# A cross-attention and expert kernel: GpSimd's turn in another order, and keys and values stored under semaphores of their own

## The diff under test

GpSimd's turn c begins with the masks of chunk c+3; then come the ones column of chunk c+2, the copy of the values of chunk c+1 and last the copy of its keys. Value and key stores count on semaphores of their own. SyncE's turn c loads chunk c+3, stores the values of chunk c+2 and then the keys of chunk c+1. ScalarE and TensorE wait on the new counts; their operations and order stay.

```diff
-                    def keep(c, s):
-
+                    def keep_v(c, s):
+                        pool.wait_ge(v_ready, c + 1)
+                        pool.sem_inc(pool_passed, 1)
+                        nc.gpsimd.tensor_copy(v_last[:, :, :], vv[:, s, :, :]).then_inc(v_copied, 1)
+
+                    def keep_k(c, s):
                         pool.wait_ge(k_ready, c * 2 + 2)
                         pool.sem_inc(pool_passed, 1)
                         nc.gpsimd.tensor_copy(k_last[:, :, :].rearrange("p n k -> p (n k)"), k_out[:, s, :]
                                               ).then_inc(last_copied, 1)
-                        pool.wait_ge(v_ready, c + 1)
-                        pool.sem_inc(pool_passed, 1)
-                        nc.gpsimd.tensor_copy(v_last[:, :, :], vv[:, s, :, :]).then_inc(last_copied, 1)
...
                     def body(c, s):
 
-                        pool.wait_ge(kv_written[s], (c - s) * 16 + 48)
-                        pool.sem_inc(pool_passed, 1)
-                        pool.wait_ge(last_copied, c * 2 + 2)
-                        pool.sem_inc(pool_passed, 1)
-                        ones(s)
-                        keep(c + 1, 1 - s)
                         pool.wait_ge(k_in_psum, c * 2 + 4)
                         pool.sem_inc(pool_passed, 1)
                         prepare(c + 3, 1 - s, (c + s) * 24 + 96)
+                        pool.wait_ge(v_written[s], (c - s) * 8 + 32)
+                        pool.sem_inc(pool_passed, 1)
+                        pool.wait_ge(v_copied, c + 1)
+                        pool.sem_inc(pool_passed, 1)
+                        ones(s)
+                        keep_v(c + 1, 1 - s)
+                        keep_k(c + 1, 1 - s)
...
                         load_chunk(sp, c + 3, 1 - s)
-                        store(c + 1, 1 - s)
+                        store_v(c + 2, s)
+                        store_k(c + 1, 1 - s)
...
-                        act.wait_ge(kv_written[1 - s], (c + s) * 16 + 16)
+                        act.wait_ge(k_written[1 - s], (c + s) * 8 + 16)
                         act.sem_inc(act_passed, 1)
                         act.wait_ge(stage_sems[0]["s1_free"], c * 4 + S1_START)
                         act.sem_inc(act_passed, 1)
-                        act.wait_ge(last_copied, c * 2 + 2)
+                        act.wait_ge(last_copied, c + 1)
```

More of the change, by code:

```diff
@@ L131, in build @@
         k_dram = nc.dram_tensor("k_scratch", [NCE + 1, P, NP, KC], BF16).ap()
-        v_dram = nc.dram_tensor("v_scratch", [NCE + 1, KC, H * (DK + 1)], F32).ap()
+        v_dram = nc.dram_tensor("v_scratch", [NCE + 4, KC, H * (DK + 1)], F32).ap()
         c_dram = nc.dram_tensor("expert_weight_scratch", [NE, S], F32).ap()
@@ L340, in build @@
                 chunk_in = [sem(f"chunk_in{n}") for n in range(2)]
-                kv_written = [sem(f"kv_written{n}") for n in range(2)]
-                unmasked_ready, masked, ones_ready, less_ready, copied, last_copied, bias_in_ready = (
+                k_written = [sem(f"k_written{n}") for n in range(2)]
+                v_written = [sem(f"v_written{n}") for n in range(2)]
+                unmasked_ready, masked, ones_ready, less_ready, copied, last_copied, bias_in_ready, v_copied = (
                     sem(n) for n in ("unmasked_ready", "masked", "ones_ready", "less_ready", "copied", "last_copied",
-                                     "bias_in_ready"))
+                                     "bias_in_ready", "v_copied"))
                 k_in_psum, rest_in_psum, low_in_psum, v_in_psum = (
@@ L447, in _ @@
                     prepare(2, 0, 96)
+                    keep_v(0, 0)
                     pool.wait_ge(k_ready, 2)
@@ L450, in _ @@
                                           ).then_inc(copied, 1)
-                    keep(0, 0)
+                    keep_k(0, 0)
                     def body(c, s):
-                        pool.wait_ge(kv_written[s], (c - s) * 16 + 48)
-                        pool.sem_inc(pool_passed, 1)
-                        pool.wait_ge(last_copied, c * 2 + 2)
-                        pool.sem_inc(pool_passed, 1)
-                        ones(s)
-                        keep(c + 1, 1 - s)
                         pool.wait_ge(k_in_psum, c * 2 + 4)
@@ L495, in _ @@
                         load_chunk(sp, s, s)
-                        sp.sem_inc(kv_written[s], 16)
+                        sp.sem_inc(k_written[s], 16)
+                        sp.sem_inc(v_written[s], 16)
                     sp.wait_ge(ones_ready, 1)
@@ L505, in _, with store_v, store_k @@
                     sp.dma_start(q_all[:, :, 0:QB], q_dram[:, :, 0:QB]).then_inc(q_first_in, 16)
-                    def store(c, s):
+                    def store_v(c, s):
+                        sp.wait_ge(v_ready, c + 1)
+                        sp.sem_inc(sp_passed2, 1)
+                        sp.dma_start(v_dram[bass.ds(c, 1)].rearrange("c k n -> (c k) n"),
+                                     vv[:, s, :, :].rearrange("k h d -> k (h d)")).then_inc(v_written[s], 16)
+                    def store_k(c, s):
                         sp.wait_ge(k_ready, c * 2 + 2)
@@ L510, in store @@
                         sp.dma_start(k_dram[bass.ds(c, 1)].rearrange("c r p k -> (c r) (p k)"), k_out[:, s, :]
-                                     ).then_inc(kv_written[s], 16)
+                                     ).then_inc(k_written[s], 16)
+                    for c in range(2):
                         sp.wait_ge(v_ready, c + 1)
-                        sp.sem_inc(sp_passed2, 1)
-                        sp.dma_start(v_dram[bass.ds(c, 1)].rearrange("c k n -> (c k) n"),
-                                     vv[:, s, :, :].rearrange("k h d -> k (h d)")).then_inc(kv_written[s], 16)
+                        sp.dma_start(v_dram[c], vv[:, c, :, :].rearrange("k h d -> k (h d)")).then_inc(v_written[c], 16)
                     sp.wait_ge(k_ready, 2)
                     sp.dma_start(k_dram[0], k_out[:, 0, :].rearrange("p (n k) -> p n k", k=KC)
-                                 ).then_inc(kv_written[0], 16)
-                    sp.wait_ge(v_ready, 1)
-                    sp.dma_start(v_dram[0], vv[:, 0, :, :].rearrange("k h d -> k (h d)")).then_inc(kv_written[0], 16)
+                                 ).then_inc(k_written[0], 16)
                     sp.wait_ge(q_first_in, 16)
@@ L538, in _ @@
                     store_maxima(sp, 0, 0)
-                    for z, each, first in ((kv_written, 32, 16), (chunk_in, 48, 0)):
-                        more = 0 if z is kv_written else 2
+                    for z, each, first, more in ((k_written, 16, 16, 0), (v_written, 16, 16, 1), (chunk_in, 48, 0, 2)):
                         sp.wait_ge(z[0], (n + 1 + more) // 2 * each + first)
@@ L767, in _ @@
                     each_chunk(pe, m, body)
-                    pe.wait_ge(last_copied, m * 2 + 2)
+                    pe.wait_ge(last_copied, m + 1)
                     for g in range(NG):
```

## What the kernel has to compute

```python
q, k, v = _proj(query, Wq, bq), _proj(key, Wk, bk), _proj(value, Wv, bv)   # 16 heads of 8
scores = jnp.einsum('bhqd,bhkd->bhqk', q, k) / np.sqrt(DK)
scores = jnp.where(m == 0, jnp.float32(-1000000000.0), scores)
p = jax.nn.softmax(scores, axis=-1)
x = jnp.einsum('bhqk,bhkd->bhqd', p, v)
...
x = x + jnp.tanh(g_xattn[0]) * _L0_xattn_ref(_layernorm(x), ctx, ctx, mask, ...)
x = x + jnp.tanh(g_ffn[0]) * _L0_ffn_ref(_layernorm(x), ...)
```

## Baseline

| what | value |
|---|---|
| median of three runs | 813.25 us (812.91 to 815.93) |
| the profiled execution | 815.75 us, span 813.9 us |
| TensorE, VectorE, ScalarE, GpSimd busy | 651.3, 474.7, 390.5, 291.4 us |
| first stage: key stores of chunks 0, 1 and 9 issued at | 36.16, 46.82 and 138.45 us |
| from one key store to the next, chunks 6 to 9 | 10.96, 12.17 and 11.30 us |
| load of the queries 256 to 1,023 | 1,536 KB, issued at 38.64 us, 7.3 us to landing |
| SyncE's first load in the loop (chunk 3) | issued at 41.29 us |
| granted TensorE clock, 60 to 127 us | 0.69 to 0.84 of full speed |

### One profiled run, no edit

One profiled execution on the slowest core, in us unless ns is written; L12 is line 12 of the kernel. 1 busy time (PEld: TensorE's weight loads), 2 busy tenths in 40 slices (PEclk: granted clock), 3 DMA queues, 4 the chain that ended last, 5 costly groups with the idle time before them and its releaser, 6 DMA issues. The chain is left out here.

```text
span 813.9 us, 17005 instructions
## 1 busy us (share of the span) xinstructions
PE 651.3 (80%) x5276; PEld 401.0 (49%) x5276; DVE 474.7 (58%) x765; ACT 390.5 (48%) x913; POOL 291.4 (36%) x313
## 2 busy tenths in 40 slices
PE   3666666379979989977775598999998779999995
PEld 1444444134434434432223475555554757888884
DVE  5144345557858878760005767777776445666665
ACT  1232233146647757756771122556555135666663
POOL 3533344560000000000000446545544017888883
PEclk9587787579989989987998698899999958999999
DMA  5531111282123322312122000000000016555540
GB/s 114 138 120 29 45 45 40 67 185 87 58 62 97 106 61 78 98 31 60 55 73 49 16 1 0 1 1 1 1 2 0 2 29 228 176 176 177 176 141 26
DMA packets 49172, 58.09 MB, mean 71 GB/s; under 512 B 14727, under 2 KB 42963, under 8 KB 49123
## 3 DMA queue, kind: packets, MB, share of 16 engines
q1 hardware_dynamic: 46690, 53.95, 22.3%
q0 software_dynamic: 1952, 2.74, 1.7%
q10 hardware_dynamic: 480, 0.79, 0.4%
HBM read 51.30 MB, written 6.06 MB: 70 GB/s over the span
## 5 line engine op out<-in xcount | busy, mean ns | idle before, releaser
L274 DVE TENSOR_REDUCE mx<-ps 128x8 f32<-128x1008 f32 x160 | 189.5, 1205 | 116.8 <-PE ps L257 116.7
L995 ACT ACTIVATE probs<-ps 126x512 f32<-126x512 f32 x320 | 171.8, 595 | 110.5 <-PE ps L903 108.7
L912 PE MATMUL ps<-probs,v_two 126*9 126x256 f32 x1152 | 93.1, 396 | 12.5 <-ACT probs L995 12.4
L903 PE MATMUL ps<-q_all,k_two 64*126 64x256 bf16 x576 | 88.9, 304 | 13.1 <-DMA v_two<-v_scratch 6.5
L1701 POOL TENSOR_TENSOR scaled<-silu,c_rows 128x512 f32<-128x512 f32 x64 | 82.9, 1296 | 37.2 <-ACT silu L1664 19.0
L1366 POOL TENSOR_TENSOR pn<-pw,recips 128x1024 f32<-128x1024 f32 x32 | 60.6, 1894 | 65.2 <-DVE recips L1395 65.2
L1341 ACT ACTIVATE pw<-ps,neg_m 128x256 f32<-128x256 f32 x128 | 59.0, 473 | 49.2 <-DVE neg_m L1381 49.1
L903 PEld LDWEIGHTS ps<-q_all,k_two 64*126 64x126 bf16 x576 | 45.9, 138 | 63.5 <-issue 30.9
L244 POOL DMA_DIRECT2D q_all<-neg_p x12 | 6.5, 548 | 192.3 <-DVE neg_p L304 192.3
L1664 ACT ACTIVATE silu<-ps 128x512 f32<-128x512 f32 x64 | 38.2, 599 | 52.3 <-PE ps L1428 48.3
L1720 DVE TENSOR_TENSOR ps<-scaled,ps 128x512 f32<-128x512 f32 x64 | 44.6, 697 | 30.6 <-POOL scaled L1701 30.6
(11 more groups left out here) (236 smaller groups left out, 1154.9 us busy)
## 6 DMA issues: line engine op xcount, KB each, us to landing
c_rows<-expert_weight_scratch SPq DMA_DIRECT2D x32, 512.0 KB, 3.8
k_two<-k_scratch SPq DMA_DIRECT2D x36, 252.0 KB
k_one<-k_scratch SPq DMA_DIRECT2D x27, 252.0 KB, 2.6
w_raw<-in_W_up SPq DMA_DIRECT2D x32, 128.0 KB, 2.9
v_two<-v_scratch SPq DMA_DIRECT2D x36, 70.9 KB
k_scratch<-k_out SPq DMA_DIRECT2D x10, 252.0 KB
w_raw<-in_W_down SPq DMA_DIRECT2D x32, 64.0 KB, 3.1
q_all<-q_scratch SPq DMA_DIRECT2D x1, 1536.0 KB, 7.3
```

What stands on the lines that cost most here:

```text
L274: nc.vector.tensor_reduce(mx[:, s, :, 2 * g:2 * g + 2, :].rearrange("p a n t -> p a (n t)"), ps[:, b:b + 2, 0:4 * KC].rearrange("p b (n k) ...
L903: last = nc.tensor.matmul(ps[0:KC, bank, QB * jj:QB * jj + QB], k_tile(r, 2 * g + jj), q_all[r, 2 * g + jj, q2:q2 + QB], start=True, stop= ...
L912: last = nc.tensor.matmul(ps[32 * j:32 * j + DK + 1, AC + g // 2, QB * (g % 2):QB * (g % 2) + QB], v_tile(head_of(g, j // 2, j % 2)), prob ...
L995: nc.scalar.activation(probs[:, g % 2, 2 * b:2 * b + 2, :].rearrange("k h q -> k (h q)"), ps[0:KC, s2_bank(stage, 2 * g + b), :], ACT.Exp) ...
```

## Timing with the edit

Run time went up by 3.0%.

The changed kernel takes 838.93 us (835.47 to 840.57, four runs) against 813.95 us for the kernel before in the same series: ratio 1.0298, 95% interval 1.0257 to 1.034. It is slower by 3%. The profiled execution has a span of 836.0 us, 22.1 us more than the 813.9 us of before.

What follows compares the result with a forecast made beforehand. A new loop from key store through load, masks, ones, value and key copies was to bound first-stage turns at 11.1 us on average. First turn -4.5, turns +2.5, end -0.7: net +2 to +3 us, 815.5 us, 8 in 10 within 809 to 821.

Steps and rivals of the forecast that it cites:

- 4.5 us lost in the first turn: First turn: its load waits behind 1.5 MB of queries landing at 46 us; copies end near 51 us instead of 46.6.
- some 2.5 us gained over the eight turns behind it: First stage: turns of 11.1 us on average against 10.96 to 12.2 bring about 0.3 us each.
- 0.7 us lost at the end: End of the first stage: TensorE trails by another 0.7 us.
- three key and high copies of 0.58, about 1.6 overlapped: ScalarE's copies in the new loop, after the value copy of 0.3 us and before 0.2 us to the store.
- Key store to last issue of the load: SyncE's link in the loop: 3.84 us, less about 0.6 for the value store no longer between.
- Issue to use: Load's link in the loop, from issue to the masks' use: 3.14 us, as at the start of the kernel.
- Masks and ones: GpSimd's link in the loop, masks of chunk c+3 then ones of chunk c+2: 2.9 us.
- the forecast of 11.1 us: Average first-stage turn: loop of about 11.4 us, 0.65 less in every second turn.
- The gain that was forecast: First stage: TensorE's idle wait of 3.37 us for GpSimd's masks should nearly vanish.
- the lower clock: Counter to the faster case: TensorE waits longer in one piece and may run at its lower clock; no size given.
- The rival in the prediction by which the load lands in 2.3 us on a quiet queue: Strongest way to the other side: load lands in 2.3 us, loop takes 10.3, time 809 us; no separate chance.

## Looking back

### Why the prediction was wrong

The forecast was 815.5 us within 809 to 821, most likely no change of over 0.5%: 4.5 us lost in the first turn, some 2.5 us gained over the eight turns behind it, 0.7 us lost at the end. The kernel took 838.9 us; in its trace 8.3 us are lost in the first turn and 15.0 us over the eight turns, and 1.2 us are gained behind them.

**The main cause of the loss was seen, but its size was wrong.** GpSimd makes the masks of chunk c+3 ahead of the ones column of chunk c+2. ScalarE's value copy waits for the ones, its key copies stand behind the value copy, the key store behind those, and the next load, which the masks need, behind the key store on SyncE's queue. That loop sets the turn: 13.33 us against 11.45 before. With only the ones put ahead of the masks again the kernel took 790.2 us and a turn 8.29 us on average; with GpSimd's order left as changed and only the load put ahead of the key store it took 803.3 us and a turn 9.07. Either link, changed alone, turns the loss into a gain.

**The step that failed is "three key and high copies of 0.58, about 1.6 overlapped".** The prediction took the stretch from value copy to key store as ScalarE's own copies, 2.1 us with the value copy and the way to the store. It measured 4.22 us. Between the first key copy and the high copy behind it ScalarE waits until TensorE has projected the second half of the keys, and TensorE starts that only after the value copy: eight matmuls of 2.08 us in all and one of 0.63. The code says it: the high copy of the half projected first waits for the count of both halves. The trace of before showed it too:

```profile
110.88 0.63 PE L717 MATMUL ps<-rows_m,bias 128*128 128x504 bf16 x1
...
112.31 1.05 PE L715 MATMUL ps<-ctx_m,wk 128*128 128x126 f32 x8
...
113.20 0.38 PE L717 MATMUL ps<-rows_m,bias 128*128 128x504 bf16 x1
...
113.69 0.58 ACT L631 CAST k_high<-ps 128x504 bf16<-128x504 f32 x1 [0.53 <-PE ps L717]
```

At 113.69 us that copy waited for a matmul that began at 113.20, though its own half had ended by 111.51. With this one wait set to the copy's own half, the stretch fell to 2.36 us, the turn to 11.39 and the kernel to 823.5 us: 15 us of the 25 lost. Its first turn was still 6.8 us late.

**The other terms of the loop held.** Key store to last issue of the load: about 2.9 and 3.1 us in alternate turns (3.24 and 2.6 forecast). Issue to use: 3.06 to 3.23 us (3.14). Masks and ones: 3.00 to 3.02 us (2.9). With the projection's 2.1 us put in, the forecast of 11.1 us becomes 13.2, and 13.33 was measured.

**The first turn was the second error of size.** Forecast was 4.5 us lost, measured 8.3. The first load in the loop stands behind 1.5 MB of queries, as foreseen, but its masks began at 47.86 us and not at 46, and the projection's 2.1 us come on top here as well:

```profile
47.86 0.64 POOL L416 TENSOR_SCALAR unmasked<-mask_b 128x126 f32<-128x126 int32 x1 [10.18 <-DMA valid<-in_valid]
```

4.5 + 1.9 + 2.1 = 8.5, against the 8.3 measured.

**The gain that was forecast came and was buried.** The scores' wait for the masks fell from 3.37 to 0.22 us. Moving the masks forward is worth 2.8 us a turn where that loop is open: with the ones first the turn takes 8.29 us on average, though in some turns the scores still wait up to 1.95 us, and 11.08 us when the masks stand last as before.

**What was no cause.** Storing values and keys apart, with the masks last as before, gave 810.6 us, 0.4% under the kernel before.

**TensorE's lower clock was a part of the missing term.** In the first turn the eight projection matmuls took 2.07 us after an idle time of 7.73 us, at a granted clock of 0.50 (51.2 to 53.6 us), and 1.05 us at 56.42 us, right behind other work, at 1.00 (55.5 to 58.5 us): the levels 1.2 and 2.4 GHz. The Trainium skill, TensorE: Matmul & The Clock Gate, Part 1, says that the throttled state is the default and that activity releases it; these rows agree. In all nine turns the projection inside the loop took 2.07 or 2.08 us. What that cost is an estimate: from the start of these matmuls to the start of the high copy 2.61 us passed here (91.07 to 93.68 us, granted clock 0.50), and 1.38 us in the kernel before (112.31 to 113.69 us, 1.00), so about 1.2 us a turn and 11 us in nine turns. The prediction named the lower clock and gave it no price. The clock was no cause by itself: with the wait for the own half the projection took 2.08 us in turns of 11.26 and 11.53 us and 1.16 us in turns of 11.50 and 11.29 us, so there the turn does not follow it. It counts here because the loop holds the projection.

### What to carry to other kernels

When work moves forward in an engine's list, everything behind it inherits its waits. Write down what the moved work waits for, follow each engine's list from there until it comes back to that wait, and price the whole ring: a loop that closes through a load costs its latency every turn. For each link read the wait in the code and the releaser in the trace, not only the duration of the operation: here a copy of 0.58 us hid a projection of another engine. A step that waits for a load belongs behind the steps that others wait for, unless the load is issued a turn earlier.

### What the runs showed of the hardware that was not expected

A chunk's load of 63 KB of context, 63 KB of masks and 0.5 KB of valid flags takes about 3.1 us from its last issue to the first instruction that uses it, on a queue with little else to do (3.06 to 3.23 us over eight turns of the changed kernel, 3.08 to 3.25 us with the load ahead of the key store). The rival in the prediction by which the load lands in 2.3 us on a quiet queue did not come true. Behind the 1.5 MB of queries the same load took 47.86 - 42.18 = 5.7 us.

The Trainium skill, DMA: Bandwidth & Descriptors, section on the anatomy of one DMA, gives about 2.0 us as the fixed cost of one transfer that GpSimd issues. Here SyncE issues three, the 3.1 us stand behind the last, and no run parted them into fixed cost and transfer.
